# An earlier Exp table, four planes in bucketing's last turn, and a last convolution body in two parts

### What does this kernel compute?

```python
h = relu(layernorm(x)); x = x + attention(h, qW, kW, vW, src, dst)     # h + sum over a node's edges, exp(clip(q.k)) normed by row
h = relu(layernorm(x)); x = x + softmax_aggregate(h, src, dst) @ W + b
h = relu(layernorm(x)); x = x + appnp(h, K=10, alpha=0.1)              # ten sparse products
h = relu(layernorm(x)); x = x + relu(gcn(relu(gcn(h, W1, b1)), W2, b2))
# gcn(x, W, b): xw = x @ W; segment_sum(xw[src] * dinv[src] * dinv[dst], dst) + b, self-loops added to the edges
```

### What was edited?

The one-column Exp moves from behind bucketing to ScalarE's turn 20. The planes of groups 0 to 19 move from the end of VectorE's turn 22 to its turn 25, ahead of `vector_place`. In the last body of the second convolution VectorE handles tiles 0 to 3 and then 4 to 6, each through its three operations; part 1 has a bank of its own (`ps[0]`, whose sums are read by then), so TensorE runs transposes, transposes, products, products. The last body's store goes in three pieces: tiles 0 to 3 after part 0, tiles 4 and 5 after part 1, and the last tile from ScalarE's queue.

```diff
@@ Folded
+    def own(self, b, h):
+        return self.second is not None and h == 1 and b == len(self.w) * BODIES - 1
+    def place(self, b, h):
+        return self.second if self.own(b, h) else self.bank
...
-        pe.wait_ge(self.ready.sem, self.ready.at(b + 1))
-        if n:
+        pe.wait_ge(self.ready.sem, self.ready.at(b + 1 + self.own(b, h)))
+        if n and not self.own(b, h):
             pe.wait_ge(k.lin_out.sem, k.lin_out.at(n))
...
     def last(self):
+        b = len(self.w) * BODIES - 1
         for r in range(1, 5):
-            self.piece(len(self.w) * BODIES - 1, r)
+            if self.second is None:
+                self.piece(b, r)
+            else:
+                (self.transposes if r < 3 else self.products)(b, (r - 1) % 2)
@@ bucket_edges, vector
                     projection.low(turn - 1)
+                    if turn == GROUPS:
+                        planes(0)
                     vector_place(turn - 1)
                 if turn == EARLY + 1:
                     decode(0)
-                if turn == EARLY + 2:
-                    planes(0)
@@ bucket_edges, scalar
                     projection.copy(turn)
+                if turn == EARLY:
+                    a.activation(warm[:], k.ones[:, 0:1], ACT.Exp).then_inc(k.kv_zero.sem, 1)
...
             copy_rows(1, 0, 4, CHUNK * TURN[1])
-            a.activation(warm[:], k.ones[:, 0:1], ACT.Exp).then_inc(k.kv_zero.sem, 1)
@@ appnp_and_convolutions
+    def last_sums(i):
+        for h, (j0, j1) in enumerate(Folded.PARTS):
+            of, t = slice(j0, j1), slice(TILES - RING + j0, TILES - RING + j1)
+            for j in range(j0, j1):
+                v.wait_ge(k.low.sem, k.low.at(RING * i + j + 1))
+                v.tensor_tensor(z[:, j, :], lo[:, j, :], ps[j][:, 0:D], ALU.add).then_inc(k.free.sem, 1)
+            v.wait_ge(k.free.sem, k.free.at(RING * i + j1))
+            v.tensor_tensor(z[:, of, :], z[:, of, :], under(unit.unit[:], j1 - j0), ALU.mult).then_inc(k.msg.sem, 1)
+            v.wait_ge(k.msg.sem, k.msg.at(BODIES + h))
+            v.scalar_tensor_tensor(z[:, of, :], z[:, of, :], UNIT, UD[:, t, :], ALU.mult, ALU.add).then_inc(k.sums.sem, 1)
+            v.wait_ge(k.sums.sem, k.sums.at(i + 1 + h))
+            v.tensor_tensor(k.T[:, t, :], z[:, of, :], over(k.dinv[:, t], D), ALU.mult).then_inc(k.agg.sem, 1)
+        folded.output(i, 0)
+        folded.output(i, 1)
...
-        n = RING - 1 if b == BODIES - 1 else RING
-        sp.wait_ge(k.lin_out.sem, k.lin_out.at(2 * i + 2))
...
+        parts = Folded.PARTS if b == BODIES - 1 else ((0, RING),)
+        for j0, j1 in parts:
+            t0, t1 = RING * b + j0, min(RING * b + j1, TILES - 1)
+            sp.wait_ge(k.lin_out.sem, k.lin_out.at(2 * i + (1 if j1 < RING else 2)))
+            sp.dma_start(out[t0 * P:t1 * P, :].rearrange("(k p) f -> p k f", p=P), k.X[:, t0:t1, :]).then_inc(k.x_out.sem, 16)
+    def store_last():
+        a.wait_ge(k.lin_out.sem, k.lin_out.at(2 * both))
+        a.dma_start(out[NODES - LAST:NODES, :], k.X[0:LAST, TILES - 1, :]).then_inc(k.x_out.sem, 16)
```

More of the change, by code:

```diff
@@ L430, with __init__ @@
     PARTS = ((0, 4), (4, RING))
-    def __init__(self, k, bank, src, w, ready, finish):
+    def __init__(self, k, bank, src, w, ready, finish, second=None):
         self.k, self.bank, self.src, self.w, self.ready, self.finish = k, bank, src, w, ready, finish
+        self.second = second
+    def own(self, b, h):
+        return self.second is not None and h == 1 and b == len(self.w) * BODIES - 1
+    def place(self, b, h):
+        return self.second if self.own(b, h) else self.bank
     def piece(self, b, r):
@@ L445, in transposes @@
         j0, j1 = self.PARTS[h]
-        pe.wait_ge(self.ready.sem, self.ready.at(b + 1))
-        if n:
+        pe.wait_ge(self.ready.sem, self.ready.at(b + 1 + self.own(b, h)))
+        if n and not self.own(b, h):
             pe.wait_ge(k.lin_out.sem, k.lin_out.at(n))
         for j in range(j0, j1):
-            t = pe.transpose(self.bank[0:D, (j - j0) * P:(j - j0 + 1) * P], self.src[:, RING * (b % BODIES) + j, :], k.ident[:])
+            t = pe.transpose(self.place(b, h)[0:D, (j - j0) * P:(j - j0 + 1) * P], self.src[:, RING * (b % BODIES) + j, :], k.ident[:])
         t.then_inc(k.lin_tr.sem, 1)
@@ L458, in copy @@
             a.wait_ge(k.lin_mm.sem, k.lin_mm.at(n - 1))
-        a.activation(k.aT[h][0:D, 0:(j1 - j0) * P], self.bank[0:D, 0:(j1 - j0) * P], ACT.Copy).then_inc(k.lin_copied.sem, 1)
+        a.activation(k.aT[h][0:D, 0:(j1 - j0) * P], self.place(b, h)[0:D, 0:(j1 - j0) * P], ACT.Copy).then_inc(k.lin_copied.sem, 1)
     def products(self, b, h):
@@ L465, in products @@
         for j in range(j1 - j0):
-            t = pe.matmul(self.bank[:, j * D:(j + 1) * D], k.aT[h][0:D + 1, j * P:(j + 1) * P],
+            t = pe.matmul(self.place(b, h)[:, j * D:(j + 1) * D], k.aT[h][0:D + 1, j * P:(j + 1) * P],
                           self.w[b // BODIES][0:D + 1, 0:D],
@@ L477, in output @@
         finish(slice(t0 + j0, t0 + j1),
-                    self.bank[:, 0:(j1 - j0) * D].rearrange("p (t d) -> p t d", d=D)).then_inc(k.lin_out.sem, 1)
+                    self.place(b, h)[:, 0:(j1 - j0) * D].rearrange("p (t d) -> p t d", d=D)).then_inc(k.lin_out.sem, 1)
     def last(self):
+        b = len(self.w) * BODIES - 1
         for r in range(1, 5):
-            self.piece(len(self.w) * BODIES - 1, r)
+            if self.second is None:
+                self.piece(b, r)
+            else:
+                (self.transposes if r < 3 else self.products)(b, (r - 1) % 2)
     def end(self):
@@ L1902, in appnp_and_convolutions @@
         (a, lambda t, sums: a.activation(k.H[:, t, :], sums, ACT.Relu)),
-        (v, lambda t, sums: v.scalar_tensor_tensor(k.X[:, t, :], sums, 0.0, k.X[:, t, :], ALU.max, ALU.add))])
+        (v, lambda t, sums: v.scalar_tensor_tensor(k.X[:, t, :], sums, 0.0, k.X[:, t, :], ALU.max, ALU.add))], ps[0])
+    def last_sums(i):
[12 more added lines that the diff above has]
+        folded.output(i, 1)
     def vector():
@@ L1908, in vector @@
             v.wait_ge(k.agg.sem, k.agg.at(i))
+            if i == both - 1:
+                last_sums(i)
+                continue
             for j in range(RING):
@@ L1952, in store @@
             return
-        n = RING - 1 if b == BODIES - 1 else RING
-        sp.wait_ge(k.lin_out.sem, k.lin_out.at(2 * i + 2))
[L1955 to L1960, removed]
+        parts = Folded.PARTS if b == BODIES - 1 else ((0, RING),)
[6 more added lines that the diff above has]
+        a.dma_start(out[NODES - LAST:NODES, :], k.X[0:LAST, TILES - 1, :]).then_inc(k.x_out.sem, 16)
+    vector(), scalar(), store_last()
     blocks.tensor([k.lo, k.lo2], folded)
     blocks.sync(store)
-    sp.wait_ge(k.x_out.sem, k.x_out.at(16 * (BODIES + 1)))
+    sp.wait_ge(k.x_out.sem, k.x_out.at(16 * (BODIES + 2)))
 def store_x(k, out):
```

### Where does the old version spend its time?

The page is one execution under the profiler, slowest core; times in us unless marked ns, Lnnn a source line. Parts: engine busy times, 40 slices in busy tenths (PEclk is TensorE's granted clock), DMA queues, the critical chain, the costliest instruction groups (busy, mean ns, idle before and its releaser), DMA issues.

```text
span 4020.6 us, 123836 instructions
## 1 busy us (share of the span) xinstructions
PE 3865.3 (96%) x46183; PEld 3659.3 (91%) x46183; DVE 1831.7 (46%) x4390; ACT 1300.9 (32%) x3901; POOL 526.7 (13%) x714
## 2 busy tenths in 40 slices
PE   3879999999989999999999999999999998999998
PEld 2679999999966667999999999999999998999998
DVE  8999999999983324222222222222222222331211
ACT  1248878878871101222222222222222221111100
POOL 1015555555530000000000000000000000000000
PEclk9989999999989999999999999999999999999999
DMA  1039999999973332666656566665656665677774
GB/s 40 3 74 230 233 228 228 234 229 228 235 201 110 111 110 87 235 204 204 203 201 201 203 203 204 204 203 201 202 202 203 203 204 173 204 220 210 210 220 140
DMA packets 437987, 747.75 MB, mean 186 GB/s; under 512 B 197315, under 2 KB 330563, under 8 KB 437824
## 3 DMA queue, kind: packets, MB, share of 16 engines
q1 hardware_dynamic: 433438, 744.65, 61.9%
q10 hardware_dynamic: 4386, 0.73, 0.1%
HBM read 621.82 MB, written 83.32 MB: 175 GB/s over the span
## 4 chain that ended last, share of the span: by engine, by line
PE 89%; DVE 2%; ACT 1%; issue 1%; SPq 0%; DMA 0%; DVEq 0%; POOL 0%; ACTq 0%; POOLq 0%
PE sum L1780 49%; PE sum L1428 18%; PE pk L1167 10%; PE pr L1190 6%; PE pq L1179 3%; PE pc L1203 1%; PE l L466 1%; PE l L450 0%; PE sum L1607 0%; DVE hT L1060 0%; ACT kvs L1249 0%; SPq L1004 0%; DVE H L283 0%; ACT L300 0%; ACT L1560 0%
## 5 line engine op out<-in xcount | busy, mean ns | idle before, releaser
L1780 PE MATMUL sum<-u2b,ring 128*128 128x192 f16 x12005 | 994.0, 246 | 0.0
L1780 PEld LDWEIGHTS sum<-u2b,ring 128*128 128x128 fp8e4 x12005 | 993.0, 98 | 0.3
L1780 PE MATMUL sum<-y,ring 128*128 128x192 f16 x11662 | 962.9, 246 | 0.0
L1780 PEld LDWEIGHTS sum<-y,ring 128*128 128x128 fp8e4 x11662 | 962.2, 98 | 0.0
L1789 DVE TENSOR_TENSOR z<-lo,sum 128x96 f32<-128x96 f32 x441 | 112.1, 254 | 983.2 <-ACT lo L1804 982.9
L1167 PE MATMUL pk<-kv,hT 128*128 128x192 f16 x4900 | 486.1, 246 | 6.8 <-DVE hT L1060 3.7
L1167 PEld LDWEIGHTS pk<-kv,hT 128*128 128x128 f16 x4900 | 405.4, 99 | 13.7 <-issue 7.2
L1428 PE MATMUL sum<-u,ring 128*128 128x385 f16 x2401 | 404.4, 329 | 12.0 <-ACT u L1570 12.0
L1428 PEld LDWEIGHTS sum<-u,ring 128*128 128x128 fp8e4 x2401 | 236.0, 98 | 173.7 <-issue 12.9
L1190 PE MATMUL pr<-wv,hs_wide 128*128 128x101 f32 x2450 | 321.2, 278 | 1.7 <-POOL wv L1123 1.7
L1804 ACT ACTIVATE lo<-sum 128x96 f32<-128x96 f32 x441 | 110.6, 251 | 649.1 <-PE sum L1780 648.8
(11 more groups left out here) (244 smaller groups left out, 3471.7 us busy)
## 6 DMA issues: line engine op xcount, KB each, us to landing
ring<-adjacency_t SPq DMA_DIRECT2D x490, 800.0 KB, 4.3
ring<-adjacency SPq DMA_DIRECT2D x147, 896.0 KB, 4.9
rows<-slot_rows_d SPq DMA_DIRECT2D x249, 320.0 KB, 4.2
adjacency<-row SPq DMA_DIRECT2D x49, 800.0 KB, 4.4
adjacency_t<-col SPq DMA_DIRECT2D x49, 800.0 KB, 4.8
col<-row SPq DMA_TRANSPOSE x245, 4.5
out_dram<-X SPq DMA_DIRECT2D x6, 336.0 KB
slot_rows_d<-T SPq DMA_DIRECT2D x2, 240.0 KB
```

The source lines that it names most:

```text
L1780: m = pe.matmul(ps[r][:, 0:2 * D], w[:, t // 2, :, t % 2], n["this"][:, t, 0:2 * D], start=t == 0, stop=t == TILES - 1)
```

### How fast was the old version?

| profiled execution before | |
|---|---|
| its own time, and its span | 4022.4 us, 4020.6 us |
| TensorE busy, share of the span | 3865.3 us, 96% |
| VectorE, ScalarE busy | 1831.7 us, 1300.9 us |
| granted TensorE clock, 257 to 266 and 266 to 270 us | 0.50, 0.50 |
| granted clock, 3997 to 4005, 4005 to 4008.3, 4008.3 to 4016 us | 1.00, 0.91, 0.50 |
| last sums of TensorE end; last of the seven tiles added up (VectorE) | 4004.94, 4005.57 us |
| three operations over seven tiles, VectorE, each | 0.86 us |
| then transposes of four tiles, copy, products, output | 1.09, 0.59, 2.02, 0.56 us |
| transposes of three tiles, copy, products, output | 0.85, 0.49, 1.60, 0.46 us |
| the same TensorE steps of a body before, four tiles and three, at clock 1.00 | 0.60 and 1.06 us, 0.49 and 0.83 us |

### What was expected?

TensorE was taken to bound the whole kernel, but not where the change acts. Terms 1.4 + 1.85 + 4.1 + 0.5 gave 7.8 us less, 9.6 at full clock, weighted about 8.3: 4013.4 us, range 4010.8 to 4016.0 us.

### Did it help?

Change in run time: -0.22%.

The changed kernel takes 4011.86 us (median of 19 runs) against 4021.72 us of the kernel before (19 runs): a ratio of 0.9978, 95% interval 0.9972 to 0.9984, or 9.9 us less. Its times lie in two groups, 11 from 4010.71 to 4012.29 us (mean 4011.55) and 8 from 4013.83 to 4015.55 us (mean 4014.80); those of the kernel before spread evenly over 4019.72 to 4023.34 us. The profiled execution (4011.64 us, span 4009.8 us) is of the faster group.

What follows compares the result with a forecast made beforehand.

Steps and rivals of the forecast that it cites:

- two cases: End of the kernel: clock halved as before, 7.8 us less in sum, or full clock, 9.6 us less, chance one in three.
- The planes: Late bucketing: planes of groups 0 to 19 hold VectorE 1.38 us; in turn 25 they fit its 1.92 us idle time.
- The table load: Between bucketing and attention: VectorE waits 2.06 us for the activation behind ScalarE's 1.28 us load; 1.85 us go.
- All of this carries to the end: Whole kernel: savings in bucketing and at the table load, 1.4 + 1.85 us, count fully in the summed gain.
- The end: Behind the last sums: overlapped steps bring the last output at 4012.2 instead of 4016.35 us; full clock takes 1.8 us more off.
- The smaller, split store: Last store, at the kernel's end: smaller and split over two queues, an estimated 0.5 us less.
- The way to a slower kernel: Attention, starting 3.2 us earlier, meets slot rows not landed, idles, runs 25 us at half clock: loses some 12 us; slower 0.02.

### Why was the prediction right, and which term was off?

It said 4013.4 us, 4010.8 to 4016.0, with 0.55 for faster by over 0.2%; measured were 4011.86 us against 4021.72 us, 0.22% less (0.16 to 0.28). The main cause of the gain is the end of the kernel: from the last sums to the last output the chain took 11.41 us before and takes 5.27 us in the changed kernel's profiled execution. Another 3.5 us come from bucketing: with its two moves alone the kernel took 4017.89 us. The point of the forecast is a weighted mean of two cases (by its own terms 7.85 and 9.65 us less, weighted 8.45 and not 8.3, so 4013.2 us), and no execution took it: the times end at 4012.29 us and begin again at 4013.83 us. Full clock had one chance in three in the forecast and came in 11 of 19 executions, so it did not foresee on which side the median would lie.

- **The planes, 1.38 us in a turn that VectorE bounds and free in the last one.** Right: the stretch from turn 20 to the end of turn 22 became 1.37 us shorter, and in turn 25 VectorE still idles 0.76 us for the rank where it had idled 1.92 us.
- **The table load, 1.85 us.** Right: attention begins 3.47 us earlier, of which 1.37 us are the planes', 0.23 us had been there at turn 20 already, and the other 1.87 us lie at the load, which hides in 2.55 us of ScalarE's idle time. The copies behind it bring no other load: the trace shows 1.28 us for the one load and no other until attention. That agrees with the Trainium skill, "ScalarE: Activation LUTs", section "Table sets: the hidden batching unit", by which cheap functions are in every set.
- **All of this carries to the end.** Right: with the two moves in bucketing alone the kernel took 4017.89 us against 4021.36 us, 3.47 us less, and ten of its 11 times lie below the lowest before.
- **The end, 4.1 us less at halved clock and 5.9 us at full clock, with one chance in three of full clock.** The order of the steps was right, and the size at full clock; the odds were not. The profiled execution kept the clock at 1.00 to its last product and saved 6.14 us, and 11 of 19 times lie in the faster group, at a mean of 4011.55 us, about half a microsecond below the 4012.1 us that the forecast's sum at full clock gives; the sum at halved clock, 4013.9 us, is 0.9 us below the slower group's mean of 4014.80 us. Of the 3.25 us between the two groups 0.8 lie outside the span, between its end and the device time; the spans differ by 2.4 us, where the forecast put 1.8 us on the clock. The forecast leaned to the halved clock because the trace of the kernel before shows it halved there; that it is not lost is part of the gain. With TensorE filled up with useless products in the gaps of the changed kernel's end, all ten times lay at or below 4012.64 us and none in the group above 4013.8 us, where 8 of 19 had been. With 38 useless products in the old end, the same four steps of the old order took 0.64, 1.13, 0.51 and 0.91 us instead of 1.09, 2.02, 0.85 and 1.60 us: 2.37 us of clock alone in that kernel's traced execution. Its median fell by only 1.4 us, with an interval that includes no change, so other executions of it may have lost the clock. By the traced executions some 2.4 of the 6.14 us are the clock, and some 3.8 the new order: an estimate.
- **Within the order**, the split of the sums does most: TensorE starts its transposes 0.73 us behind the last sums instead of 3.36 us, 2.63 us earlier. The second bank is worth about 1.1 us by estimate: with both parts through one bank the kernel took 4013.59 us, and 7.60 us from the last sums to the last output, of which some 1.2 us were lost clock.
- **The smaller, split store, 0.5 us.** Right in the span, off in the device time: from the last output to the end of the span it is 3.5 us, against 4.3 us before and 4.2 us with the store as before and all else changed. With that store put back the faster group's mean was 4011.96 us, 0.4 us more, but the slower group's was 4014.04 us, 0.8 us less than the changed kernel's. Over all runs the means differ by 0.2 us. In seven of the eight slower executions of the changed kernel the device time was 2.5 to 2.9 us above the span, in the others 1.7 to 1.9 us; with the store on SyncE's queue alone it was 1.7 to 1.8 us in all eleven. Why is open.
- **The way to a slower kernel**, attention meeting rows that have not landed and running its first 25 us at half clock, did not occur: TensorE waited 1.8 us for attention's first operand where it had waited 3.7 us. In the two profiled executions its first products did run at 0.50 for longer, about 5.9 us instead of 3.6 us (mean clock 0.68 from 266 to 276 us, before 0.70 from 270 to 276 us); still the last of attention's products with `kv` began 3.4 us earlier, at 1136.8 instead of 1140.2 us.

What stays open: no execution of the changed kernel's slower group was traced. That the clock falls there among the products is inferred, from the ten runs with filled gaps and from the trace of the kernel with both parts through one bank, in which the clock went from 1.00 to 0.50 during the first products and the last products took 1.60 us. The Trainium skill, "TensorE: Matmul & The Clock Gate", section "Part 1: The HAM clock gate", says that the default state is throttled and activity releases it, and that the number of slow matmuls of one kernel, while the clock comes up, varies from run to run. The two groups would be a variation of the same kind where the clock falls; no trace here shows both cases of one kernel.

### What carries over to other kernels?

A chain of short dependent steps behind dense TensorE work pays twice: for its idle time, and for the clock that the idle time may lose. Size both cases from rows at either clock level, give each a chance, and remember that less idle time may also raise the chance of the faster level: with the gaps filled all ten times lay in the faster group, without filling 11 of 19, and with 2.70 us of idle time in one piece 4 of 11 times lay in the faster of its two groups. Work moved off a critical place is free only where a row shows idle time at the new place: here 1.92 us of VectorE's took 1.47 us of planes, and 2.55 us of ScalarE's took 1.5 us of load and activation.

### What did the runs show of the hardware that was not expected?

- How soon the clock falls behind the last work on TensorE varies. In the kernel before it fell about 2.8 us behind the last sums (mean 0.91 from 4005 to 4008.3 us). Where the end of that kernel was filled with useless products it fell about 0.2 us behind the last product (end at 4013.48 us; mean 0.58 from 4013.6 to 4014.2 us), in the changed kernel about 0.9 us behind it, and where both transposes wait for both parts about 2.9 us behind it (end at 4006.01 us; mean 0.98 from 4007 to 4009 us).
- Work with short gaps does not always hold the clock: with both parts through one bank it fell about 2.9 us behind the last sums (mean 0.80 from 4003 to 4004.2 us), although the transposes of four tiles and some of their products had run in between.
- With the last store on ScalarE's queue, the device time exceeded the span by 2.0 to 3.0 us in all 22 runs of the two variants with more idle time on TensorE (both transposes after both parts; both parts through one bank), against 1.7 to 1.9 us with the gaps filled. The traces do not show where this time lies.
